# Two Mamba layers, an expert layer and a butterfly layer: the softplus parts summed on TensorE, and a ninth read-out on GpSimd

## The chip, the cores and the metric

The kernel runs on one core of a Trainium2 chip. The metric is the device time of one execution in microseconds, the median of several. The engines are called TensorE (PE in the profile), VectorE (DVE), ScalarE (ACT), GpSimd (POOL) and SyncE (SP, which only issues DMAs here).

## What is computed

`x` has 8 sequences of 512 rows of 256 numbers. Four sublayers follow one another, each added to `x` and normalised per row: a Mamba layer, a layer of 8 experts, a second Mamba layer, and a layer whose hidden transform is a butterfly. The change lies in the two Mamba layers. Cut to its core, one of them computes (D_INNER 512, D_STATE 16, causal convolution of 4 taps):

```python
xz = x @ in_proj_w.T;  x1, z = split(xz)
u = silu(conv(x1) + conv_b)
dt_low, Bv, Cv = split(u @ x_proj_w.T)
delta = softplus(dt_low @ dt_proj_w.T + dt_proj_b)
dA  = exp(delta[..., None] * A)               # A = -exp(A_log)
dBu = delta[..., None] * Bv * u[..., None]
h = dA[t] * h + dBu[t]                        # for every t
y[t] = sum_n h[:, n] * C[t, n]
out = (y + u * D) * silu(z) @ out_proj_w.T
```

## The kernel before

**Tiles and steps.** A batch is one sequence; `g` counts the 16 batches of both layers, `lay` is the layer, `b` the batch in it (B = 8). The 512 channels are C = 4 chunks of 128. In the scan a tile holds 32 channels times 4 groups of states on 128 partitions, and two states side by side in its 1024 columns. A batch has 32 steps: step s works on chunk c = s // 8, pair of states j = s // 4 % 2 and quarter s % 4. All engines walk the same 32 steps with a program of their own, each in its own order, and meet through semaphores.

**What a step is.** ScalarE: `decays` (L808) writes exp(delta * A) into one of two halves of the PSUM tile `ring` (two instructions at L825, a small one at L823); for step s it waits until step s-2 has been read, or, where that one belongs to GpSimd, scanned. GpSimd: `input_terms` (L564) writes delta * u * B into one of six buffers `dbu` (L579). VectorE: `scan` (L1392) runs the recurrence (L1398), then `read_out` (L1401) multiplies the states with C into `prod` (L1408). For the steps that `by_pool` (L282) names, now s % 4 == 1, the scan writes into `dbu`, and GpSimd does the read-out (L583, L591). GpSimd runs up to five steps ahead with its terms, so its read-out of step t is issued after its terms of step t+5.

**Sums.** TensorE's `state_sum` (L1139) adds the products of four steps into the PSUM bank `y[:, c % 2]`: sum n takes steps 4n to 4n+3 and is issued at TensorE's step 4n+5, ahead of all else of that step. Its first two waits are `pe.wait_ge(prod_made, dve_reads(last))` and `pe.wait_ge(pool_prod, pool_reads(last))`, where `last` is step 4n+3. `gate` (L1411) on VectorE reads the finished bank of a chunk and so frees it (`y_free`).

**The next batch.** Between the steps the engines prepare batch g+1, at steps given in tables written out by hand (L263 to L271): TensorE transposes x (`pre_T`), computes the projection (`pre_X`), the convolution (`conv`, L1082), at step 17 the x_proj product (`pre_xdbl`, L1093), at steps 18 and 19 the four dt products (`pre_dt`, L1100), and at steps 21 and 23 the output product of the batch before (`project`, L1121). ScalarE copies them; at step 16 it applies Silu to z (L801) and to u (L769), at step 18 it copies the x_proj result (L775), which waits for TensorE, at 20 and 21 it takes dt: |v| into `du` and max(v, 0) into `delta` (L782, L783), at 22 exp(-|v|) (L788), at 23 ln(1 + ...) over `du` (L792). Softplus is the sum `delta + du`.

**The addition.** `input_chunk` (L542) on GpSimd adds the two (L546) and multiplies the sum with u into `du` (L549), chunk 0 at step 28 of the batch before, chunks 1, 2 and 3 at steps 1, 8 and 15 of its own batch. SyncE stores both to memory (`store_chunk`) and loads them in the layout of the scan (`spread_chunk`) into `delta_rep` and `du_rep`. SyncE's queue keeps an order (`batch_inputs`, L381): chunk 1 comes behind the C rows, which wait for the read-outs of step 31 and before. In the first batch of each layer VectorE does the additions (L1487, L1491).

**Layer 1** also does, in its batches 0 to 3, the addition of the expert outputs for batches 4 to 7: on GpSimd a gather at step 5, on VectorE three-operand additions and statistics at step 15, on ScalarE a normalisation at step 24.

Of the kernel before, what the change touches and what calls it, by code (L numbers as in the profile page):

```python
# [5 lines left out]
ALU = mybir.AluOpType  # L6
# [10 lines left out]
def build(nc, hbm, out):  # L17
# [25 lines left out]
    with ctx:  # L43
# [3 lines left out]
        def sem(name):  # L47
            return ctx.enter_context(nc.semaphore(name))
# [41 lines left out]
        STEPS = GROUPS * Q  # L90
        DBU = 6
        PRODS = 2 * Q
        POOL_READ = (1,)
        SUM_LAG = 2
        with ExitStack() as own:
            def sb1(name, shape, dt=FP32):
# [98 lines left out]
        dt_ps, dt_sb, sp_exp, ln_ready = sem("dt_ps"), sem("dt_sb"), sem("sp_exp"), sem("ln_ready")  # L195
        ln_first = sem("ln_first")
        delta_ready, du_ready = sem("delta_ready"), sem("du_ready")
        dd_stored = [sem(f"dd_stored{c}") for c in range(C)]
        rep_loaded = [sem("rep_loaded0"), sem("rep_loaded1")]
        stack_made = sem("stack_made")  # L200
# [51 lines left out]
        def is_last(b):  # L252
# [11 lines left out]
                     out=(21, 21, 23, 23))  # L264
        ACT_AT = dict(z=(2, 2, 4, 4), xT=(6, 6), x=(8, 8, 13, 13), conv=(10, 11, 15, 16), u=16, xdbl=18,
                      dt=(20, 20, 21, 21), exp=22, ln=23, norm=31)
        DVE_AT = dict(gate=(18, 20, 27, 3), res=(23, 25), stats=26, expert=15)
        POOL_AT = dict(delta=(28, 1, 8, 15), norm=31, gather=5, expert=21)
        ACT_AT["expert"] = 24
        EARLY = 4  # L270
        PE_AT["gate"], ACT_AT["gate"] = (5, 7, 10), (6, 8, 12)  # L271

        NORMS = [("mamba", 0, b) for b in range(B)] + [("expert", 0, b) for b in range(EARLY)]
# [6 lines left out]
            return NORMS.index((kind, lay, b))  # L280

        def by_pool(t):  # L282
            return t % Q in POOL_READ

        def conv_count(g, c):

# [223 lines left out]
        def _(pool):  # L510
# [30 lines left out]

            def input_chunk(g, c):  # L542

                pool.wait_ge(ln_ready, g + 1)
                pool.wait_ge(u_ready, g + 1)
                nc.gpsimd.tensor_tensor(out=delta[:, c, :], in0=delta[:, c, :], in1=du[:, c, :],  # L546
                                        op=ALU.add).then_inc(delta_ready, 1)
                pool.wait_ge(delta_ready, C * g + c + 1)
                nc.gpsimd.tensor_tensor(out=du[:, c, :], in0=delta[:, c, :], in1=half(u, g)[:, c, :],  # L549
                                        op=ALU.mult).then_inc(du_ready, 1)  # L550

# [165 lines left out]
        def _(act):  # L717
# [72 lines left out]
            def delta_ln(g):  # L790
                act.wait_ge(sp_exp, g + 1)
                nc.scalar.activation(du[:, :, :], du[:, :, :], ACT.Ln, bias=1.0).then_inc(ln_ready, 1)  # L792

            def take_z(g, c):
                act.wait_ge(z_ps, C * g + c + 1)
                ge(act, out_ps, 2 * (g - 1))
                nc.scalar.activation(half(yz, g)[:, c, :], pj[:, c % 2, :], ACT.Copy).then_inc(z_sb, 1)
# [52 lines left out]
            def mamba(lay):  # L850
# [23 lines left out]
                for b in range(B):  # L874
                    g = b + lay * B
                    for s in range(STEPS):
# [6 lines left out]
                        if b < B - 1:  # L883
                            for k in range(K):
                                if s == ACT_AT["xT"][k]:
                                    pre_xT(g + 1, k)
                            for c in range(C):
                                if s == ACT_AT["x"][c]:
                                    take_x(g + 1, c)
                            for c in range(C):  # L890
                                if s == ACT_AT["conv"][c]:
                                    take_conv(g + 1, c)
                            if s == ACT_AT["u"]:
                                pre_u(g + 1)
                            if s == ACT_AT["xdbl"]:
                                pre_xdbl(g + 1, R)
                            for c in range(C):
                                if s == ACT_AT["dt"][c]:
                                    take_dt(g + 1, c)
                            if s == ACT_AT["exp"]:  # L900
                                delta_exp(g + 1)
                            if s == ACT_AT["ln"]:
                                delta_ln(g + 1)
                        if b and s == ACT_AT["norm"]:
                            normalise(b - 1, norm_no("mamba", lay, b - 1))
                        if not lay and b >= 2:
# [102 lines left out]
        def _(pe):  # L1009
# [45 lines left out]
            def first_spread(g):  # L1055

                lay = g // B
                for i in range(Q):
                    for k, t in enumerate((delta, du)):
                        if i == 0:  # L1060
                            pe.wait_ge((delta_ready, du_ready)[k], C * g + 1)
                        elif i == 1:
                            pe.wait_ge(dt_sb, C * (g + 1))
                        else:
                            pe.wait_ge((delta_copied, du_copied)[k], Q * lay + i - 1)
# [42 lines left out]
            def gate_Z(g, c):  # L1108
# [9 lines left out]
                                         start=(k == 0), stop=(k == K - 1))  # L1118
                i.then_inc(z_ps, 1)

            def project(g, i):  # L1121

                pe.wait_ge(y_free, C * (g + 1))
# [15 lines left out]
            def state_sum(g, n):  # L1139
# [5 lines left out]
                if j == 0:  # L1145
                    if n == 0 and g % B == 0:
                        pe.wait_ge(delta_copied, Q * (g // B + 1))
                        pe.wait_ge(du_copied, Q * (g // B + 1))
                    ge(pe, y_free, C * g + c - 1)
                    if c == 1 and 2 <= g < B:  # L1150
                        pe.wait_ge(lg_sb, g - 1)
                    pe.wait_ge(skip_made, C * (g // B + 1))
# [32 lines left out]
            def mamba(lay):  # L1185
# [13 lines left out]
                for b in range(B):  # L1199
                    g = b + lay * B  # L1200
                    for s in range(STEPS):
# [6 lines left out]
                        if b < B - 1:  # L1208
# [11 lines left out]
                            for c in range(C):  # L1220
                                if s == PE_AT["dt"][c]:
                                    pre_dt(g + 1, R, c)
                        if b:
                            for i in range(TT):
                                if s == PE_AT["out"][i]:
                                    project(g - 1, i)
# [164 lines left out]
        def _(dve):  # L1391
# [79 lines left out]
            def mamba(lay):  # L1471
# [10 lines left out]
                for c in range(C):  # L1482
                    if c < C - 1:
                        dve.wait_ge(ln_first, (C - 1) * lay + c + 1)
                    else:
                        dve.wait_ge(ln_ready, g + 1)
                    nc.vector.tensor_tensor(out=delta[:, c, :], in0=delta[:, c, :], in1=du[:, c, :],  # L1487
                                            op=ALU.add).then_inc(delta_ready, 1)
                    dve.wait_ge(delta_ready, C * g + c + 1)
                    dve.wait_ge(u_ready, g + 1)  # L1490
                    nc.vector.tensor_tensor(out=du[:, c, :], in0=delta[:, c, :], in1=half(u, g)[:, c, :],  # L1491
                                            op=ALU.mult).then_inc(du_ready, 1)
# [242 lines left out]
```

## Time and profile before

| | us |
|---|---|
| median of 3 runs | 2571.01 (2567.12 to 2572.83) |
| profiled execution | 2571.03 |
| its span | 2568.9 |
| VectorE busy | 1882.0 |
| GpSimd busy | 1875.4 |
| TensorE busy | 1852.4 |
| ScalarE busy | 1313.2 |

The eight batches of layer 0 run from about 50 to 920 us of the span, the experts to about 1400, the batches of layer 1 to about 2310, and then the last layer. A timeline row gives the start, the time from there to the end of the last instruction in the row, the engine and the line; "x3" is three instructions of one kind in a row, and the bracket at its end is the idle time of the engine before it and who ended it. A TensorE product of fp32 numbers has two records, so "x8" is four products.

### The profile page before, as it was taken

To read this page: it belongs to the slowest core of one execution; us is meant where nothing else is said; L and a number is where in the kernel's file an instruction comes from. 1 tells how busy PE (TensorE), PEld (TensorE's weight loads), DVE (VectorE), ACT (ScalarE), POOL (GpSimd) and SP (SyncE) were. 2 spreads that over 40 slices of the span, in tenths; PEclk is the share of its full clock that TensorE was granted. 3 is DMA by queue.
4 is the path that set the end of the run, shared out by engine and by line. 5 is a ranking of instruction groups with operands and counts; after the bars stand their busy time and mean duration, and the time that the engine had idled before them with its cause. 6 is when DMAs were issued, how large, how long until landed. Compare 5 with 4: busy or idle time off the path is not lost. (4 is left out here: it accounts for less than half of the span.)

```text
span 2568.9 us, 27931 instructions
## 1 busy us (share of the span) xinstructions
PE 1852.4 (72%) x8792; PEld 908.7 (35%) x8792; DVE 1882.0 (73%) x1463; ACT 1313.2 (51%) x2458; POOL 1875.4 (73%) x1018
## 2 busy tenths in 40 slices
PE   6766767677676443999995657676776767449997
PEld 2112222222222222888882111222222222116665
DVE  4999999999999962000035999999999999991222
ACT  5756667575666511222233565665756667442221
POOL 3999999999999927870004989999999999980000
PEclk9887978889797666999997868787787978669999
DMA  6664544635455235876534443536354544612000
GB/s 176 169 156 108 129 101 102 150 91 132 105 116 133 64 97 188 300 267 202 185 118 119 97 119 89 134 75 161 83 128 102 125 124 95 135 41 78 33 33 25
DMA packets 193376, 313.89 MB, mean 122 GB/s; under 512 B 32081, under 2 KB 83665, under 8 KB 190946
## 3 DMA queue, kind: packets, MB, share of 16 engines
q1 hardware_dynamic: 187010, 285.09, 43.3%
q0 software_dynamic: 6240, 27.27, 2.9%
q8 instruction: 62, 1.02, 0.2%
q14 instruction: 64, 0.52, 0.1%
HBM read 251.99 MB, written 56.10 MB: 120 GB/s over the span
## 5 line engine op out<-in xcount | busy, mean ns | idle before, releaser
L579 POOL TENSOR_TENSOR dbu<-du_rep,rows_bc 128x1024 f32<-128x1024 f32 x512 | 1193.5, 2358 | 96.4 <-DVE du_rep L1452 44.6
L1398 DVE TENSOR_TENSOR_SCAN ring<-ring,dbu 128x1024 f32<-128x1024 f32 x384 | 876.4, 2282 | 19.4 <-ACT ring L825 18.6
L825 ACT ACTIVATE ring<-delta_rep,a_neg 128x512 f32<-128x512 f32 (+1 forms) x1024 | 658.3, 674 | 0.8
L1408 DVE TENSOR_TENSOR prod<-ring,rows_bc 128x1024 f32<-128x1024 f32 x384 | 470.2, 1224 | 13.2
L1161 PE MATMUL y<-prod,stack 128*32 128x512 f32 x2048 | 333.1, 782 | 124.0 <-POOL prod L591 99.2
L823 ACT ACTIVATE ring<-zero_col 128x1 f32<-128x1 f32 x512 | 87.5, 171 | 588.8 <-DVE prod L1408 537.1
L591 POOL TENSOR_TENSOR prod<-dbu,rows_bc 128x1024 f32<-128x1024 f32 x128 | 301.7, 2357 | 22.7 <-DVE dbu L1398 22.6
L1398 DVE TENSOR_TENSOR_SCAN dbu<-ring,dbu 128x1024 f32<-128x1024 f32 x128 | 291.9, 2280 | 33.0 <-ACT ring L825 30.0
L1157 PE MATMUL y<-u,skip 32*32 32x512 f32 x512 | 106.2, 913 | 239.8 <-DVE prod L1408 208.0
L1601 DVE TENSOR_TENSOR yt<-pj,b 128x512 f32<-128x512 f32 x23 | 15.9, 692 | 329.2 <-PE pj L1291 329.2
L1089 PE MATMUL pj<-xs,taps 32*32 32x509 f32 (+3 forms) x1792 | 201.3, 591 | 9.3 <-ACT xs L757 9.3
L534 POOL TENSOR_SCALAR ve<-mv 128x4 f32<-128x4 f32 x32 | 7.3, 227 | 271.1 <-DVE mv L1461 269.8
L1117 PE MATMUL pj<-xT,w_in 128*128 128x512 f32 x256 | 145.4, 720 | 80.2 <-ACT x L834 57.8
L1161 PEld LDWEIGHTS y<-prod,stack 128*32 128x32 f32 x2048 | 66.1, 132 | 379.9 <-issue 343.7
L657 POOL DMA_INDIRECT yg<-y_sorted,dest x32 | 31.9, 998 | 214.1 <-DMA y_sorted<-yt 205.6
L1291 PE MATMUL pj<-w,hid 128*128 128x256 f32 x736 | 162.7, 379 | 0.0
L1291 PEld LDWEIGHTS pj<-w,hid 128*128 128x128 f32 x736 | 138.1, 190 | 17.9
L1105 PE MATMUL pj<-xd_row,w_dt 16*128 16x512 f32 (+1 forms) x112 | 85.6, 904 | 72.5 <-ACT delta L783 48.5
L1666 DVE TENSOR_TENSOR x<-x,pj 128x512 f32 x16 | 11.0, 688 | 160.1 <-PE pj L1370 160.1
L1078 PE MATMUL pj<-xT,w_in 128*128 128x512 f32 x224 | 109.7, 635 | 23.3 <-ACT xT L721 23.3
L937 ACT ACTIVATE hid<-ring,b 128x256 f32<-128x256 f32 x92 | 38.6, 471 | 167.7 <-PE ring L1278 167.7
L1134 PE MATMUL pj<-w_out,yz 128*128 128x256 f32 x512 | 122.6, 383 | 0.0
(198 smaller groups left out, 2569.1 us busy)
## 6 DMA issues: line engine op xcount, KB each, us to landing
delta_rep<-chunk_scratch SPq DMA_DIRECT2D x248, 256.0 KB, 4.5
du_rep<-chunk_scratch SPq DMA_DIRECT2D x248, 256.0 KB, 7.5
w<-in_W SPq DMA_DIRECT2D x46, 1024.0 KB, 5.6
rows_bc<-xdbl_scratch SPq DMA_DIRECT2D x256, 128.0 KB, 3.1
chunk_scratch<-delta SPq DMA_DIRECT2D x62, 256.0 KB, 2.1
chunk_scratch<-du SPq DMA_DIRECT2D x62, 256.0 KB, 2.4
bf_w<-in_up_w POOLq DMA_DIRECT2D x7, 1024.0 KB, 8.6
bf_w<-in_down_w POOLq DMA_DIRECT2D x7, 1024.0 KB, 7.3
```

What stands on the lines that cost most here:

```text
L579: nc.gpsimd.tensor_tensor(out=dbu[:, t % DBU, :, :], in0=du_rep[:, c % 2, i:i + 1, :].broadcast_to([P, 2, L]), in1=rows_bc[:, 0, 2 * j:2 * ...
L591: nc.gpsimd.tensor_tensor(out=prod[:, t % PRODS, :, :], in0=dbu[:, t % DBU, :, :], in1=rows_bc[:, 1, 2 * j:2 * j + 2, :], op=ALU.mult).the ...
L825: a = nc.scalar.activation(ring[:, s % 2, i, i:L], delta_rep[:, c % 2, q, i:L], ACT.Exp, scale=a_neg[:, c, q, 2 * j + i:2 * j + i + 1])
L1078: i = nc.tensor.matmul(pj[:, c % 2, :], w_in[:, k, c * P:(c + 1) * P], xT[:, k, :], start=(k == 0), stop=(k == K - 1))
L1089: i = nc.tensor.matmul(pj[rows, c % 2, k:L], taps[rows, c, PAD - k, :], xs[rows, c % 2, 0:L - k], start=(k == 0), stop=(k == PAD), tile_po ...
L1117: i = nc.tensor.matmul(pj[:, c % 2, :], w_in[:, k, DI + c * P:DI + (c + 1) * P], xT[:, k, :], start=(k == 0), stop=(k == K - 1))
L1134: m = nc.tensor.matmul(bank, half(yz, g)[:, c, i * P:(i + 1) * P], w_out[:, c, :], start=False, stop=(c == C - 1))
L1157: nc.tensor.matmul(y[rows, c % 2, :], skip[rows, c, :], half(u, g)[rows, c, :], start=True, stop=False, tile_position=(DL * q, DL * q))
L1161: m = nc.tensor.matmul(y[DL * q:DL * (q + 1), c % 2, :], stack[:, :], prod[:, (Q * n + q) % PRODS, i, :], start=False, stop=(j == PAIRS - ...
L1291: m = nc.tensor.matmul(banks[6 + s][:, r * D:(r + 1) * D], hid[:, f, r * P:(r + 1) * P], w2[:, s, f, :], start=(f == 0), stop=(f == FB - 1))
L1398: nc.vector.tensor_tensor_scan(out=term if by_pool(t) else decay, data0=decay, data1=term, initial=0.0, op0=ALU.mult, op1=ALU.add).then_in ...
L1408: nc.vector.tensor_tensor(out=prod[:, s % PRODS, :, :], in0=ring[:, s % 2, :, :], in1=rows_bc[:, 1, 2 * j:2 * j + 2, :], op=ALU.mult).then ...
```

## The change

- `by_pool` names a ninth step, s = 15, besides s % 4 == 1.
- `input_chunk` no longer adds. For every batch but the first of a layer, TensorE forms `delta + du` as two products with the identity in the bank `y[:, 1]` (`join_delta`, at its steps 24, 25, 26 and 28 of the batch before, at step 25 behind the sum), and ScalarE copies the bank over `delta` (`take_delta`, at its steps 24, 25, 27 and 28, after the decays). Each join waits for the copy before it; the first waits for ln and for the bank. ScalarE's copy waits for the join.
- GpSimd's multiplication (L549) waits for the copy; its steps move from 28, 1, 8, 15 to 29, 1, 6, 12.
- VectorE's `gate` of chunk 1 moves from step 20 to step 19.
- The sum that opens chunk 3 on TensorE, which uses the same bank, waits for the last copy.

```diff
-        POOL_READ = (1,)
+        POOL_READ, POOL_READ_TOO = (1,), (15,)
@@
-        DVE_AT = dict(gate=(18, 20, 27, 3), res=(23, 25), stats=26, expert=15)
-        POOL_AT = dict(delta=(28, 1, 8, 15), norm=31, gather=5, expert=21)
+        DVE_AT = dict(gate=(18, 19, 27, 3), res=(23, 25), stats=26, expert=15)
+        POOL_AT = dict(delta=(29, 1, 6, 12), norm=31, gather=5, expert=21)
+        PE_AT["delta"], ACT_AT["delta"] = (24, 25, 26, 28), (24, 25, 27, 28)
@@ def by_pool(t)
-            return t % Q in POOL_READ
+            return t % Q in POOL_READ or t % STEPS in POOL_READ_TOO
+        def later_chunks(g, c):
+            return C * (g - g // B - 1) + c + 1
@@ def input_chunk(g, c)
-                pool.wait_ge(ln_ready, g + 1)
+                pool.wait_ge(delta_made, later_chunks(g, c))
                 pool.wait_ge(u_ready, g + 1)
-                nc.gpsimd.tensor_tensor(out=delta[:, c, :], in0=delta[:, c, :], in1=du[:, c, :],
-                                        op=ALU.add).then_inc(delta_ready, 1)
-                pool.wait_ge(delta_ready, C * g + c + 1)
@@ ScalarE
+            def take_delta(g, c):
+                act.wait_ge(delta_ps, later_chunks(g, c))
+                nc.scalar.activation(delta[:, c, :], y[:, 1, :], ACT.Copy).then_inc(delta_made, 1)
@@ ScalarE, in the loop of the steps, behind exp and ln
+                            for c in range(C):
+                                if s == ACT_AT["delta"][c]:
+                                    take_delta(g + 1, c)
@@ TensorE
+            def join_delta(g, c):
+                if c:
+                    pe.wait_ge(delta_made, later_chunks(g, c - 1))
+                else:
+                    pe.wait_ge(ln_ready, g + 1)
+                    pe.wait_ge(y_free, C * (g - 1) + 2)
+                for k, t in enumerate((delta, du)):
+                    m = nc.tensor.matmul(y[:, 1, :], ident[:, :], t[:, c, :], start=(k == 0), stop=(k == 1))
+                m.then_inc(delta_ps, 1)
@@ def state_sum(g, n)
                     ge(pe, y_free, C * g + c - 1)
+                    if c == C - 1 and g % B < B - 1:
+                        pe.wait_ge(delta_made, later_chunks(g + 1, C - 1))
@@ TensorE, in the loop of the steps, behind the dt products
+                            for c in range(C):
+                                if s == PE_AT["delta"][c]:
+                                    join_delta(g + 1, c)
```

## Rows read from the trace of the kernel before

**Rows 1.** The page, busy us, share of the span and instructions.
```profile
PE 1852.4 (72%) x8792; PEld 908.7 (35%) x8792; DVE 1882.0 (73%) x1463; ACT 1313.2 (51%) x2458; POOL 1875.4 (73%) x1018
```

**Rows 2.** Waits, 150 to 811: us in total, times, longest us.
```profile
PE y L1161 <- POOL prod L591: 27.5, 7, 6.9
...
DVE dbu L1398 <- ACT ring L825: 19.0, 6, 4.0
...
DVE ring L1398 <- ACT ring L825: 6.0, 6, 1.0
```

**Rows 3.** Timeline of VectorE in the fourth batch of layer 0.
```profile
428.17 1.22 DVE L1408 TENSOR_TENSOR prod<-ring,rows_bc 128x1024 f32<-128x1024 f32 x1
432.39 2.29 DVE L1398 TENSOR_TENSOR_SCAN dbu<-ring,dbu 128x1024 f32<-128x1024 f32 x1 [2.99 <-ACT ring L825]
...
438.64 2.29 DVE L1398 TENSOR_TENSOR_SCAN ring<-ring,dbu 128x1024 f32<-128x1024 f32 x1
...
456.36 2.30 DVE L1398 TENSOR_TENSOR_SCAN ring<-ring,dbu 128x1024 f32<-128x1024 f32 x1 [1.00 <-ACT ring L825]
...
459.83 2.28 DVE L1398 TENSOR_TENSOR_SCAN dbu<-ring,dbu 128x1024 f32<-128x1024 f32 x1
```

**Rows 4.** Timeline of ScalarE in the same batch.
```profile
422.56 0.17 ACT L823 ACTIVATE ring<-zero_col 128x1 f32<-128x1 f32 x1 [0.97 <-DVE prod L1408]
...
427.79 1.91 ACT L769 ACTIVATE u<-u 128x2048 f32<-128x2048 f32 x1
...
455.03 1.30 ACT L825 ACTIVATE ring<-delta_rep,a_neg 128x512 f32<-128x512 f32 x2
```

**Rows 5.** Timeline of GpSimd in the same batch.
```profile
392.17 6.95 POOL L579 TENSOR_TENSOR dbu<-du_rep,rows_bc 128x1024 f32<-128x1024 f32 x3 [1.25 <-DMA du_rep<-chunk_scratch]
...
424.99 2.35 POOL L591 TENSOR_TENSOR prod<-dbu,rows_bc 128x1024 f32<-128x1024 f32 x1
427.48 9.29 POOL L579 TENSOR_TENSOR dbu<-du_rep,rows_bc 128x1024 f32<-128x1024 f32 x4
```

**Rows 6.** Timeline of TensorE in the same batch.
```profile
427.48 1.92 PE L1161 MATMUL y<-prod,stack 128*32 128x512 f32 x16 [3.22 <-POOL prod L591]
429.75 3.63 PE L1096 MATMUL pj<-u,w_x 128*48 128x512 f32 x8 [0.34 <-ACT u L769]
...
457.06 1.89 PE L1134 MATMUL pj<-w_out,yz 128*128 128x256 f32 x8
```

**Rows 7.** Groups by line, 300 to 700: busy us, mean ns, idle before.
```profile
L591 POOL TENSOR_TENSOR prod<-dbu,rows_bc 128x1024 f32<-128x1024 f32 x30 | 70.6, 2353 | 0.2 <-DVE dbu L1398 0.2
...
L546 POOL TENSOR_TENSOR delta<-delta,du 128x512 f32<-128x512 f32 x15 | 19.1, 1271 | 1.0 <-ACT du L792 1.0
...
L757 ACT ACTIVATE xs<-pj 128x512 f32<-128x512 f32 x14 | 7.5, 579 | 0.3 <-PE pj L1078 0.3
```

**Rows 8.** Timeline of TensorE in batch 5 of layer 1.
```profile
2041.62 3.64 PE L1161 MATMUL y<-prod,stack 128*32 128x512 f32 x16 [4.28 <-POOL prod L591]
2045.19 4.73 PE L1096 MATMUL pj<-u,w_x 128*33 128x512 f32 x8
```

**Rows 9.** Windows: PE, PEld, DVE, ACT, POOL busy, then PEclk (granted), DMA, GB/s.
```profile
427.00:431.00 4.00, 3.17 (x19) 0.91 (x20) 2.36 (x2) 3.96 (x5) 3.86 (x3) 1.00 1.06 208
...
441.00:450.00 9.00, 9.00 (x28) 1.81 (x28) 8.97 (x6) 8.67 (x16) 9.00 (x5) 0.50 0.00 1
450.00:459.00 9.00, 9.00 (x48) 7.64 (x48) 7.90 (x6) 7.60 (x10) 8.44 (x6) 1.00 0.35 117
```

**Rows 10.** Timeline of TensorE in the fourth batch, two projections of one chunk each.
```profile
410.76 3.68 PE L1078 MATMUL pj<-xT,w_in 128*128 128x512 f32 x8
```

**Rows 11.** Batches 0 to 3 of layer 1: one wait, one ScalarE timeline row.
```profile
ACT u L764 <- PE pj L1089: 31.6, 9, 6.2
...
1616.67 2.06 ACT L834 ACTIVATE x<-x,shift,rstd 128x256 f32<-128x256 f32 x4
```

More of the change, by code:

```diff
@@ L197, in build @@
         delta_ready, du_ready = sem("delta_ready"), sem("du_ready")
+        delta_ps, delta_made = sem("delta_ps"), sem("delta_made")
         dd_stored = [sem(f"dd_stored{c}") for c in range(C)]
@@ L1060, in first_spread @@
                         if i == 0:
-                            pe.wait_ge((delta_ready, du_ready)[k], C * g + 1)
+                            pe.wait_ge((delta_ready, du_ready)[k], C * (g, lay)[k == 0] + 1)
                         elif i == 1:
@@ L1488, in mamba @@
                                             op=ALU.add).then_inc(delta_ready, 1)
-                    dve.wait_ge(delta_ready, C * g + c + 1)
+                    dve.wait_ge(delta_ready, C * lay + c + 1)
                     dve.wait_ge(u_ready, g + 1)
```

## Prediction

> **What bounds the kernel now.** I read the busy shares first: VectorE and GpSimd are both busy 73% of the span [rows 1]. In the two Mamba layers the first two run almost without a gap, so the table cannot say which of them a saved microsecond would shorten. The waits say it. In six batches of layer 0, VectorE's scan waits for ScalarE's decays 12 times, up to 4.0 us, and not once for GpSimd; TensorE waits for a GpSimd read-out seven times, 27.5 us in all [rows 2]. VectorE is thus the engine that sets the length of a batch, with two stalls in it that ScalarE makes. The timeline of the fourth batch shows both: the scan of step 17 starts at 432.39 after 2.99 us of waiting, that of step 24 at 456.36 after 1.00 us [rows 3]. All times below are counted from that scan of step 17, as "+x".
>
> The first stall is a chain on ScalarE. The decays of step 16 start at 422.56 on the product of step 14, then come a table load and the two Silu passes (the second at 427.79), then the decays of step 17 [rows 4]. VectorE ended its product of step 16 at 429.4. GpSimd works ahead: it starts step 8 at 392.17 after waiting for a DMA, ends its read-out of step 13 at 427.34, and then makes four more terms without a pause, steps 19 to 22 [rows 5]. TensorE's sum of steps 12 to 15 waits 3.22 us for that read-out; behind it the x_proj product runs from 429.75 to 433.38, and the last `project` group ends at 458.95 [rows 6].
>
> **The ninth read-out, what it saves.** One read-out leaves VectorE per batch, 1.22 us as in rows 3, and one of 2.353 us comes to GpSimd; three of the four additions of 1.271 us (chunks 1 to 3) leave GpSimd ahead of step 17, and the fourth after it [rows 7]. GpSimd's load falls by 4 x 1.271 - 2.353 = 2.7 us per batch. But the product removed is that of step 15, and it lies between the product of step 14, from which ScalarE's chain starts, and the scan of step 17, where the chain ends. VectorE comes to step 17 1.15 us sooner and waits 1.15 us longer. In the nine batches with a 3 us stall there (batches 1 to 6 of layer 0, 4 to 6 of layer 1) the saving is nothing.
>
> The Trainium skill (Perfetto Trace Analysis, Identifying the Most-Contended Engine) tells to optimise first the engine with the highest occupancy. Here both such engines lose work, and by that rule the kernel gets faster; that is rival A.
>
> **What the ninth read-out costs.** TensorE's sum of steps 12 to 15 stands at its step 17, ahead of the x_proj product, and must now wait for the read-out of step 15. GpSimd issues that one only after its terms of step 20. From the end of the read-out of step 13: 0.14 + 2 x 2.33 (terms 19, 20) + 2.35 (read-out), less 1.34 (the addition that no longer stands between step 8 and here) = +5.8 us. It ends at 427.34 + 5.8 = 433.1, or +0.75, where TensorE got its last product at -5.05. Over the nine batches I take +1.0.
> From there the chain is serial: sum, x_proj product, ScalarE's copy of it (step 18, 0.57 us and 0.1 of latency), ScalarE's decays of step 19 (1.4 us). The scan of step 19 stood at 438.64, or +6.25 [rows 3]. The product needed 3.63 us and the sum 1.92 [rows 6]: ends at 1.0 + 0.15 + 1.92 + 3.63 + 2.1 = +8.8, 2.6 us late. That is the low end, with TensorE at full clock. It would have stood idle for 9 us by then. A nearby case is batch 5 of layer 1: after 4.28 us of waiting for GpSimd the same sum took 3.64 us and the same product 4.73 [rows 8]. The granted clock there and elsewhere after such gaps is the lower of its two levels: 0.50 in 441 to 450, after a gap of nearly 5 us, against 1.00 in 427 to 431 [rows 9]. With 3.64 + 4.73 the decays end at +11.5 and the scan of step 19 is 5.3 us late. I take this value, as its row is nearest. The high end, both at half clock (3.64 + 7.26), is 7.8 us.
> The Trainium skill (TensorE: Matmul & The Clock Gate, Why this matters for your kernels) warns of idle gaps between bursts; rows 9 agree, 0.50 after a gap.
>
> Behind it, ScalarE's dt, exp and ln steps follow one another and shift along: the scan of step 24 comes 18.1 us after the decays of step 19, which adds about 0.4 us to the stall of step 24. Nothing later absorbs the shift, since VectorE has no other idle time in the batch.
>
> **The join on TensorE and ScalarE.** A join is two matmuls of 128x512, and four such take 3.68 us, so 1.85 us [rows 10]; its copy from PSUM is like the xs copy, 0.58 us [rows 7]. ScalarE copies chunk 0 behind the decays of step 24. That ends at 456.33 [rows 4], but TensorE is at `project` until 458.95 [rows 6]. Without any shift from the chain above: join 1.85, copy 0.73, decays of step 25 1.39, gives 462.9, where the scan of step 25 started at 459.83 [rows 3]: 3.1 us late; with the average of the nine batches, in which `project` ends 2.1 us behind those decays, 2.5. The second join stands behind a sum of 1.92 us, so it ends 3.8 us after the first, and the decays of step 26 wait for its copy: another 1.5 us. The joins alone cost 4.0 us per batch. With ScalarE shifted by 5.3 us it is otherwise. From the last two dt products to the end of `project` TensorE worked 18 us on end, 441 to 459, of which the first nine at half clock because of the gap ahead of them [rows 9]. In the changed kernel x_proj and dt follow one another with smaller gaps. At full clock that work takes 13.5 us, starts at +13.9 and ends at +27.4, ahead of the decays of step 24 (+29.3), and both joins are hidden; at half clock as today it ends at +31.9, and the walk gives 2.9 + 1.5 = 4.4. I take 0.5, near the first. Joins 2 and 3 find room: scan and product of step 26 and the statistics cover them. At the start of a batch GpSimd waits for the copied chunk 0 some 5 us longer than today, and its read-out of step 29 then ends up to 0.9 us behind VectorE's product of step 31, from which the load of chunk 1 follows; 0.4 us for that.
>
> **Sum.** Nine batches: 5.3 (step 19) + 0.4 (step 24) + 0.5 (joins) + 0.4 (DMA) = 6.6, so 59 us. Three batches of layer 1 (1 to 3) have an expert addition at step 15 and no stall at step 17, so there 1.15 us is saved. Against it stands ScalarE's expert normalisation of 2.06 us at step 24, now behind the copy, which makes step 25 some 3.7 to 5.2 us late, and the multiplication moved to step 12, 1.3 us ahead of a read-out for which TensorE, ScalarE and VectorE wait already (ScalarE waits 31.6 us for TensorE's convolution in this stretch) [rows 11]: 4.5 each, 13.5 us. Batch 0 of layer 0 has the chain but no `project`: 3. Batch 0 of layer 1: 0. The last batch of each layer has nothing to prepare: 0. Total +75.5 us. The profiled execution took 2571.03 us (span 2568.9), equal to the median, so 2571 + 75.5 = 2646.5; I say 2646 us.
> Low end: 3.1 x 9 + 10 = 38, 2609 us. High end: 10.5 (5.3 + 0.4 + 4.4 + 0.4) x 9 + 18 + 5 = 117, 2688 us.
>
> **Rivals.**
> A: faster. The mechanism is the load itself: GpSimd, with 2.7 us less per batch, brings the read-out of step 15 early enough. The point is -1.6 (x_proj then ends within the 2.5 us that the decays of step 19 have to spare), 2.6 us sooner than I work out. Then joins must be hidden too, which needs `project` to end 4 us sooner. Gain between 1.15 x 4 + 2 x 0.5 = 5.6 us and, if the stall of step 17 shrank as well, 1.15 x 16 = 18 us: 2553 to 2565 us. For it: 73% on both engines. Against it: the stall rows. Chance 0.09.
> B: gain and small costs cancel, within 0.2% (5 us, about what a measurement here can tell from no change). 0.06.
> C: only one half bites. Joins alone: 4.0 x 9 + 12 = 48, 2619 us; the read-out alone 5.3 x 9 + 3 = 51, 2622 us. 0.15.
> D: both, as forecast, 2609 to 2688 us. 0.67.
> E: both, with the read-out of step 15 pushed later from batch to batch by late DMAs, above 2690 us. 0.03.
> Slower by over 0.2%: C, D and E, 0.85; same 0.06; faster 0.09. The range 2600 to 2690 holds C and D and leaves out 0.18.
>
> **What would show it.** Right: TensorE's wait for GpSimd at line 1161's sum grows to some 8 to 9 us per batch; ScalarE's x_dbl copy waits for TensorE in each of the nine batches; the scan of step 19 starts 3 to 8 us late; the stall at step 17 is 4.1 us in place of 3.0; ScalarE waits for TensorE before the first delta copy; GpSimd's busy time falls by about 40 us while it idles more. Wrong: the stall at step 17 stays at 3.0 or shrinks (the chain does not start at step 14), or the scan of step 19 does not wait (GpSimd runs further ahead than its row of step 8 says), or the batches keep their length.

## The result, and the profile after

The changed kernel takes 2667.86 us in the median of 4 runs (2666.41 to 2667.91), the kernel before beside it 2569.07 us (2565.54 to 2572.83). The ratio is 1.0386, with a 95% interval of 1.0369 to 1.0403: slower by 99 us. The forecast was slower, 2646 us, with a range of 2600 to 2690. Sign and range hold; the middle of the forecast is 22 us too low. One term, the joins, is 30 us too low by itself, and others that were too high hide a part of it.

The page, busy us and instructions, beside rows 1:

```profile
PE 1988.5 (75%) x9016; PEld 953.2 (36%) x9016; DVE 1865.0 (70%) x1447; ACT 1342.9 (50%) x2514; POOL 1842.9 (69%) x978
```

Both engines that were fullest have less work: VectorE 17 us, GpSimd 33 us. The time went into waiting. Batches 1 to 6 of layer 0 (162 to 869 us; rows 2 are the same six batches), us in total, times, longest:

```profile
PE y L1185 <- POOL prod L594: 59.1, 7, 9.0
DVE ring L1425 <- ACT ring L833: 43.2, 19, 5.1
ACT xd_row L778 <- PE pj L1107: 43.1, 6, 8.3
DVE dbu L1425 <- ACT ring L833: 39.1, 12, 4.8
...
ACT delta L800 <- PE y L1140: 34.3, 12, 4.5
```

L1185 is the sum, L1107 the x_proj product, L778 ScalarE's copy of it, L1140 the join, L800 the copy of a chunk. VectorE waits 82.3 us for decays where it waited 25.0 [rows 2]; less the 1.15 us that each of the six batches saves, that is 50 us more, and by the first scans of the batches these six became 51.5 us longer. TensorE's waits for GpSimd's read-outs rose from 27.5 to 59.1 us, and two waits are new in kind or size: ScalarE for the x_proj product (one per batch) and for the joins (two per batch).

VectorE's timeline of the fourth batch, answering to rows 3:

```profile
449.95 1.22 DVE L1435 TENSOR_TENSOR prod<-ring,rows_bc 128x1024 f32<-128x1024 f32 x1
455.45 2.29 DVE L1425 TENSOR_TENSOR_SCAN dbu<-ring,dbu 128x1024 f32<-128x1024 f32 x1 [4.28 <-ACT ring L833]
...
465.81 2.30 DVE L1425 TENSOR_TENSOR_SCAN ring<-ring,dbu 128x1024 f32<-128x1024 f32 x1 [4.03 <-ACT ring L833]
...
483.95 2.30 DVE L1425 TENSOR_TENSOR_SCAN ring<-ring,dbu 128x1024 f32<-128x1024 f32 x1 [1.42 <-ACT ring L833]
...
490.29 2.29 DVE L1425 TENSOR_TENSOR_SCAN dbu<-ring,dbu 128x1024 f32<-128x1024 f32 x1 [2.78 <-ACT ring L833]
494.06 2.30 DVE L1425 TENSOR_TENSOR_SCAN ring<-ring,dbu 128x1024 f32<-128x1024 f32 x1 [1.48 <-ACT ring L833]
```

These are the scans of steps 17, 19, 24, 25 and 26. The first stall has grown from 2.99 to 4.28 us: what the missing product of step 15 saves is waited out here. Steps 19, 25 and 26 had no stall. The increases are 0.14 (4.28 - 2.99 - 1.15), 4.03, 0.42, 2.78 and 1.48, together 8.85 us; the batch is 9.0 us longer.

TensorE in the same stretch (rows 6 before):

```profile
456.05 3.64 PE L1185 MATMUL y<-prod,stack 128*32 128x512 f32 x16 [9.00 <-POOL prod L594]
459.62 4.25 PE L1107 MATMUL pj<-u,w_x 128*48 128x512 f32 x8
464.55 1.98 PE L1116 MATMUL pj<-xd_row,w_dt 16*128 16x512 f32 x4 [0.68 <-ACT xd_row L778]
468.42 3.75 PE L1116 MATMUL pj<-xd_row,w_dt 16*128 16x512 f32 x4 [1.89 <-ACT delta L786]
472.09 1.93 PE L1181 MATMUL y<-u,skip 32*32 32x512 f32 x8
473.95 3.64 PE L1185 MATMUL y<-prod,stack 128*32 128x512 f32 x16
...
484.73 1.89 PE L1156 MATMUL pj<-w_out,yz 128*128 128x256 f32 x8
486.46 1.02 PE L1140 MATMUL y<-delta,ident 128*128 128x512 f32 x2
```

and GpSimd's read-outs of steps 13 and 15, with two terms between them (rows 5 before):

```profile
446.47 2.33 POOL L594 TENSOR_TENSOR prod<-dbu,rows_bc 128x1024 f32<-128x1024 f32 x1
...
453.56 2.34 POOL L594 TENSOR_TENSOR prod<-dbu,rows_bc 128x1024 f32<-128x1024 f32 x1
```

The second ends at 455.90, or +0.45 from the scan of step 17; over the nine batches +0.6 on average (forecast +1.0). TensorE waits 9.00 us for it and starts 0.15 us later, the sum takes 3.64 us, the product 4.25. ScalarE gets it here, and later meets the joins:

```profile
463.90 0.59 ACT L778 ACTIVATE xd_row<-pj 48x512 f32<-48x512 f32 x1 [7.17 <-PE pj L1107]
...
482.62 1.30 ACT L833 ACTIVATE ring<-delta_rep,a_neg 128x512 f32<-128x512 f32 x2
488.38 0.60 ACT L800 ACTIVATE delta<-y 128x512 f32<-128x512 f32 x1 [4.46 <-PE y L1140]
...
492.15 0.60 ACT L800 ACTIVATE delta<-y 128x512 f32<-128x512 f32 x1 [1.89 <-PE y L1140]
```

ScalarE stands still for 4.46 us in front of the first copy, with the decays of step 25 behind it in its queue. TensorE is at `project` until 486.62 and only then comes to the join. Where the clock stood meanwhile (columns as in rows 9):

```profile
456.00:464.00 8.00, 7.82 (x24) 1.74 (x24) 5.75 (x4) 0.82 (x3) 7.81 (x4) 0.69 0.00 0
464.00:472.00 8.00, 5.56 (x8) 1.77 (x8) 6.16 (x4) 7.96 (x16) 6.17 (x3) 0.73 0.04 9
472.00:478.00 6.00, 6.00 (x26) 1.27 (x26) 5.93 (x5) 5.77 (x10) 4.66 (x2) 0.50 0.00 0
478.00:487.00 9.00, 9.00 (x42) 7.73 (x42) 7.51 (x5) 5.87 (x7) 4.74 (x3) 1.00 0.23 60
```

From 472 to 478, in the sum of steps 16 to 19, the granted clock was 0.50, the lower level, as before the change, although the gap ahead of the last two dt products had shrunk from 4.7 to 1.9 us.

### The profile page after: what moved, and what is told of

It reads as the page before. It is cut to its first block and busy times, and to the rows that moved or that the text cites. A ratio compares the mean times of both kernels' runs of the same rounds, so it can differ in the third digit from the quotient of the medians.

```text
span 2666.0 us, 28393 instructions
## 1 busy us (share of the span) xinstructions
PE 1988.5 (75%) x9016; PEld 953.2 (36%) x9016; DVE 1865.0 (70%) x1447; ACT 1342.9 (50%) x2514; POOL 1842.9 (69%) x978
## 5 line engine op out<-in xcount | busy, mean ns | idle before, releaser
L1425 DVE TENSOR_TENSOR_SCAN ring<-ring,dbu 128x1024 f32<-128x1024 f32 x368 | 839.8, 2282 | 82.7 <-ACT ring L833 82.3
L1185 PE MATMUL y<-prod,stack 128*32 128x512 f32 x2048 | 349.4, 816 | 189.2 <-POOL prod L594 178.2
L1435 DVE TENSOR_TENSOR prod<-ring,rows_bc 128x1024 f32<-128x1024 f32 x368 | 450.5, 1224 | 12.7
L1425 DVE TENSOR_TENSOR_SCAN dbu<-ring,dbu 128x1024 f32<-128x1024 f32 x144 | 328.4, 2281 | 84.3 <-ACT ring L833 84.3
L594 POOL TENSOR_TENSOR prod<-dbu,rows_bc 128x1024 f32<-128x1024 f32 x144 | 339.7, 2359 | 21.9 <-DVE dbu L1425 21.9
L1185 PEld LDWEIGHTS y<-prod,stack 128*32 128x32 f32 x2048 | 67.3, 135 | 459.6 <-issue 434.1
L1181 PE MATMUL y<-u,skip 32*32 32x512 f32 x512 | 108.0, 927 | 163.6 <-DVE prod L1435 100.5
L1128 PE MATMUL pj<-xT,w_in 128*128 128x512 f32 x256 | 154.2, 758 | 71.2 <-ACT x L842 52.4
L1128 PEld LDWEIGHTS pj<-xT,w_in 128*128 128x128 f32 x256 | 59.6, 245 | 177.0 <-issue 141.5
L552 POOL TENSOR_TENSOR du<-delta,u 128x512 f32<-128x512 f32 x56 | 71.5, 1276 | 74.1 <-ACT delta L800 74.0
```

Source lines behind the costliest of these rows:

```text
L594: nc.gpsimd.tensor_tensor(out=prod[:, t % PRODS, :, :], in0=dbu[:, t % DBU, :, :], in1=rows_bc[:, 1, 2 * j:2 * j + 2, :], op=ALU.mult).the ...
L1128: i = nc.tensor.matmul(pj[:, c % 2, :], w_in[:, k, DI + c * P:DI + (c + 1) * P], xT[:, k, :], start=(k == 0), stop=(k == K - 1))
L1181: nc.tensor.matmul(y[rows, c % 2, :], skip[rows, c, :], half(u, g)[rows, c, :], start=True, stop=False, tile_position=(DL * q, DL * q))
L1185: m = nc.tensor.matmul(y[DL * q:DL * (q + 1), c % 2, :], stack[:, :], prod[:, (Q * n + q) % PRODS, i, :], start=False, stop=(j == PAIRS - ...
L1425: nc.vector.tensor_tensor_scan(out=term if by_pool(t) else decay, data0=decay, data1=term, initial=0.0, op0=ALU.mult, op1=ALU.add).then_in ...
L1435: nc.vector.tensor_tensor(out=prod[:, s % PRODS, :, :], in0=ring[:, s % 2, :, :], in1=rows_bc[:, 1, 2 * j:2 * j + 2, :], op=ALU.mult).then ...
```

## The experiments

Theory: two orders of issue cost the time. (1) On TensorE the sum that waits for the ninth read-out stands ahead of x_proj, on which ScalarE and then VectorE depend. (2) On ScalarE the copy stands ahead of the decays and waits for a join behind `project`. Rivals: the added work itself on ScalarE and TensorE, the full GpSimd, and the clock.

**One half at a time.** The kernel before with only the ninth read-out:

```diff
-        POOL_READ = (1,)
+        POOL_READ, POOL_READ_TOO = (1,), (15,)
@@ def by_pool(t)
+            return t % Q in POOL_READ or t % STEPS in POOL_READ_TOO
```

> The kernel before with the ninth read-out (step 15) on GpSimd and nothing else: the additions stay on GpSimd at steps 28, 1, 8, 15. Theory (order): TensorE's sum of steps 12 to 15 stands ahead of the x_proj product and waits for GpSimd; the read-out of step 15 ends 1.3 us later than in the changed kernel (the addition is still ahead of it), so the scan of step 19 waits some 5 us in each of nine batches, no stall at steps 25 and 26. 5.9 x 9 plus about 8 in the others: +60 us, 2629 us (2610 to 2645). Rival (load): only the engines' loads count; VectorE has 1.2 us less and GpSimd 2.4 us more per batch, GpSimd has room: 2551 to 2571 us.

Measured 2632.24 us, ratio 1.0245 (1.0228 to 1.0262). The changed kernel with only the joins:

```diff
-        POOL_READ, POOL_READ_TOO = (1,), (15,)
+        POOL_READ, POOL_READ_TOO = (1,), ()
```

> The changed kernel without the ninth read-out: the four joins on TensorE and copies on ScalarE alone. Theory (order): the first join stands behind the project group of the batch before, so ScalarE's copy and with it the decays of step 25 come 2.5 us late, those of step 26 1.5 us: 4 us in nine batches, 4 to 5 in batches 1 to 3 of layer 1, no stall at step 19: +50 us, 2619 us (2605 to 2632). Rival (load): ScalarE gets 4 x 0.58 = 2.3 us of 109 more and TensorE 7.4, both have idle time, GpSimd loses 5.1: 2571 us or less. The two halves together make 110 where the whole change made 99, since a late ScalarE gives TensorE time.

Measured 2619.39 us, ratio 1.0193 (1.0176 to 1.0210). The theory gave 2629 and 2619; the load rival would have had both at or below 2571. Alone the halves cost 64 and 51 us, together 99: they overlap, but by 16 us, not by the 23 that my own figures amount to (51 and 48 of rival C, less 75.5). With the read-out alone the scan of step 19 waits 4.2 to 6.4 us in the nine batches, those of steps 25 and 26 do not wait, and that of step 24 waits 1.3 us. Its row in the fourth batch:

```profile
477.31 2.30 DVE L1398 TENSOR_TENSOR_SCAN ring<-ring,dbu 128x1024 f32<-128x1024 f32 x1 [1.30 <-ACT ring L825]
```

With the joins alone batches 2 to 6 of layer 0 show stalls of 1.7 us at step 25, 1.48 at step 26, and 1.41 at step 24. So its time was met in part by luck: 2.5 us had been expected at step 25, and the rise of 0.4 at step 24 was not in that theory.

**TensorE's order at step 17.** The changed kernel, x_proj first:

```diff
+                        if b < B - 1 and s == PE_AT["xdbl"]:
+                            pre_xdbl(g + 1, R)
                         if t >= STEPS * lay * B and t % Q == 0:
                             state_sum(t // STEPS, t % STEPS // Q)
...
-                            if s == PE_AT["xdbl"]:
-                                pre_xdbl(g + 1, R)
```

> The changed kernel, with TensorE's x_proj product issued ahead of the sum of steps 12 to 15 at its step 17. Nothing is added or left out. Theory: the x_proj product no longer waits for GpSimd, the stall at step 19 (3 to 5 us) goes, those at 25 and 26 stay or grow a little: -4 us in nine batches, about 2625 us (2612 to 2640). Rival (clock): the loss comes from TensorE at the lower clock after its idle time; the idle time stays, the sum and what follows stay slow, and less than half of the 4 us comes back: 2650 us or more.

Measured 2615.18 us, ratio 1.0184 (1.0167 to 1.0201), 10 us better than expected. Not an instruction was taken away, GpSimd's read-out of step 15 ends no sooner than it did (+0.8 in the fourth batch, +0.45 before), and 53 us are gone. In batches 1 to 6 ScalarE's wait for the product falls from 43.1 to 14.1 us, and no scan of step 19 waits:

```profile
ACT xd_row L778 <- PE pj L1107: 14.1, 6, 2.7
```

So (1) is shown: the order, not the read-out's work, makes the stall. More came back than expected because `project` ends sooner as well: the stall of step 25 falls from 2.3 to 1.4 us, averaged over the nine batches.

**Later copies.** The changed kernel with the joins and copies later, the first two copies by two steps:

```diff
-        PE_AT["delta"], ACT_AT["delta"] = (24, 25, 26, 28), (24, 25, 27, 28)
+        PE_AT["delta"], ACT_AT["delta"] = (25, 26, 27, 28), (26, 27, 28, 29)
```

> The changed kernel, with the joins at TensorE's steps 25, 26, 27, 28 and ScalarE's copies at 26, 27, 28, 29 (before: 24, 25, 26, 28 and 24, 25, 27, 28). Theory: TensorE is through with project and the first join when ScalarE comes to the copy, so the stalls at steps 25 and 26 (3.8 us together) go and step 19 stays: 3.8 x 9 + 4 x 3 + 1: -47 us, about 2620 us (2610 to 2635). Rival: the stall only moves to steps 27 to 30, or GpSimd, which gets chunk 0 later, comes late with the first terms of the next batch: above 2650 us.

Measured 2692.29 us, ratio 1.0481 (1.0463 to 1.0498). The expectation of 2620 us was wrong: the rival's mechanism won. The stalls at steps 25 and 26 did go, in every batch; but GpSimd's multiplication of chunk 0 waits for the copy, and GpSimd lost its lead. The fifth batch of layer 0 on four timelines. GpSimd:

```profile
496.51 1.27 POOL L552 TENSOR_TENSOR du<-delta,u 128x512 f32<-128x512 f32 x1 [8.11 <-ACT delta L800]
...
520.65 2.34 POOL L594 TENSOR_TENSOR prod<-dbu,rows_bc 128x1024 f32<-128x1024 f32 x1
```

TensorE:

```profile
523.14 2.63 PE L1185 MATMUL y<-prod,stack 128*32 128x512 f32 x16 [4.18 <-POOL prod L594]
```

ScalarE:

```profile
542.12 0.60 ACT L849 ACTIVATE yg<-y 128x512 f32<-128x512 f32 x1 [5.98 <-PE y L1195]
```

VectorE:

```profile
544.04 2.30 DVE L1425 TENSOR_TENSOR_SCAN ring<-ring,dbu 128x1024 f32<-128x1024 f32 x1 [4.73 <-ACT ring L833]
```

In the first of these rows GpSimd has idled 8.1 us; its read-out of step 29 ends at 522.99 and TensorE's sum waits for it; what stands behind the sum comes late, ScalarE waits 5.98 us for a transpose, and the scan of step 7 4.73 us. In the last three full batches of layer 1 the same delay shows at step 16 instead, some 5 us. It is the same mechanism as with the read-out of step 15, at another place.

**Both orders mended.** x_proj first, and the second half of `project` behind the second join instead of ahead of the first:

```diff
-                     out=(21, 21, 23, 23))
+                     out=(21, 21, 25, 25))
```

> x_proj ahead of the sum at TensorE's step 17, and the second half of project moved from step 23 to 25, behind the second join; joins and copies at the steps of the changed kernel. Theory: the first join ends at +24.0, before ScalarE comes to its copy (+24.4), the second at +27.8; with nothing in the way of the copies the stalls at steps 25 and 26 go as well: 2615 - 3 x 9 - 10 = 2578 us (2570 to 2590). Rival: the copies' own time on ScalarE is what costs, 2.3 us per batch: 2605 us or more.

Measured 2575.02 us, ratio 1.0020 (1.0010 to 1.0029). All joins, all copies and the ninth read-out are in it, and 93 of the 99 us are gone; against the run with x_proj first, moving the half of `project` took 40 us off. In batches 2 to 6 of layer 0 the scans wait at steps 17 (4.3 us) and 24 (1.4) alone. The waits of batches 1 to 6:

```profile
DVE dbu L1425 <- ACT ring L833: 26.2, 6, 4.8
...
ACT delta L800 <- PE y L1140: 24.7, 18, 1.9
...
DVE ring L1425 <- ACT ring L833: 9.2, 6, 2.1
```

ScalarE still waits for joins, but for 1.9 us at most and in its spare time. In batches 2 to 6 the added work of ScalarE and TensorE costs nothing but the 0.4 us of step 24. The 6 us that are left in the whole are a balance: batches 0 and 1 of layer 0 are 1.9 and 2.2 us longer than before, batches 1 and 2 of layer 1 are 4.5 and 2.7 us shorter. This shows (2): in the fourth batch the first join now ends 0.6 us before ScalarE has done the decays of step 24.

**The rest.** The same with VectorE's gate of chunk 1 back at its old step:

```diff
-        DVE_AT = dict(gate=(18, 19, 27, 3), res=(23, 25), stats=26, expert=15)
+        DVE_AT = dict(gate=(18, 20, 27, 3), res=(23, 25), stats=26, expert=15)
```

> As the run with x_proj first and project split, and VectorE's gate of chunk 1 back at step 20. Theory: at step 19 the gate (0.68 us) stands ahead of the product of step 20 from which ScalarE's exp and ln chain starts, so the stall at step 24 is 1.41 in place of 1.0; at step 20 it stands behind it. 0.4 us in 14 batches: 2575 - 6 = 2569 us (2565 to 2572). Rival: the 0.4 us belong to the added copies: 2575 us.

Measured 2568.85 us, ratio 0.9999 (0.9989 to 1.0009): the stall of step 24 is back at 1.0 us, and the kernel equals the one before. The fourth batch:

```profile
458.89 2.30 DVE L1425 TENSOR_TENSOR_SCAN ring<-ring,dbu 128x1024 f32<-128x1024 f32 x1 [0.96 <-ACT ring L833]
```

The 6 us between the two runs belong to the moved gate, an edit that I had not costed.

**The clock.** Seven products of 128x512 into `pj[:, 0]` while TensorE waits for the read-out of step 15:

```diff
+                        if b < B - 1 and s == PE_AT["xdbl"]:
+                            pe.wait_ge(conv_sb, C * (g + 1) + 3)
+                            for _ in range(7):
+                                nc.tensor.matmul(pj[:, 0, :], ident[:, :], w_in[:, 0, 0:L], start=True, stop=True)
```

> The changed kernel, and in the idle time of TensorE ahead of its sum of steps 12 to 15 seven products of 128x512 into a bank that nobody needs then; no result changes. Theory: the late read-out is the cause and the clock enlarges it; with the filler the sum takes 1.9 in place of 3.5 us and x_proj 3.6, so the stall at step 19 falls from about 4 to 2.6 us and the whole by 8 to 18 us: 2654 us (2648 to 2662). Rival: the lower clock has no part in the time of the chain: 2668 us or a little more.

Measured 2645.73 us, ratio 1.0293 (1.0277 to 1.0309). Some 6 us of added products per batch (7 x 0.92, rows 10) make the kernel 22 us faster, more than the upper end that I gave. Its trace is of the slowest of the four executions (2654.7 us), so it shows the gain only in part. In three of the nine batches the sum behind the filler takes 1.92 us and the scan of step 19 waits 1.5 to 1.7; in the other six the sum takes 2.9 to 3.5 us. In batches 2 and 4 of layer 0, where step 19 waits 4.7 us, the read-out of step 15 itself ends 0.8 to 0.9 us later than in the changed kernel. Two more products ahead of the third dt product:

```diff
+                                    if c == 2:
+                                        pe.wait_ge(y_free, C * g + 1)
+                                        for _ in range(2):
+                                            nc.tensor.matmul(y[:, 0, :], ident[:, :], w_in[:, 0, 0:L], start=True, stop=True)
                                     pre_dt(g + 1, R, c)
```

> The run filled, and two more such products, into y[:, 0] ahead of the third dt product, where TensorE waits 1.9 us for ScalarE. Question: is it the lower clock of the dt products and the sum of steps 16 to 19 (3.75 and 1.93 + 3.3 us, twice their time at full clock) that keeps project so late that the joins are not hidden? If so, these take 1.9, 1.1 and 1.9 us, project ends some 4 us sooner, and the stalls at steps 25 and 26 (2.4 and 1.5 us) go but for a remainder: 2646 - 35 = 2610 us (2605 to 2630). If the clock stays low all the same, because of the dt products themselves, the 1.7 us of filler only delay them: 2646 to 2660 us.

Measured 2637.4 us, ratio 1.0261 (1.0246 to 1.0277): 8 us off in place of 35, between the ranges of the two answers. Its trace holds both. TensorE from the second filler on, in batch 3 (the fourth) of layer 0 and in batch 5:

```profile
461.57 2.96 PE L1253 MATMUL y<-w_in,ident 128*128 128x512 f32 x4
464.47 3.78 PE L1116 MATMUL pj<-xd_row,w_dt 16*128 16x512 f32 x4
468.18 1.93 PE L1181 MATMUL y<-u,skip 32*32 32x512 f32 x8
470.04 3.21 PE L1185 MATMUL y<-prod,stack 128*32 128x512 f32 x16
...
694.25 3.52 PE L1253 MATMUL y<-w_in,ident 128*128 128x512 f32 x4
697.70 2.09 PE L1116 MATMUL pj<-xd_row,w_dt 16*128 16x512 f32 x4
699.72 1.06 PE L1181 MATMUL y<-u,skip 32*32 32x512 f32 x8
700.71 1.92 PE L1185 MATMUL y<-prod,stack 128*32 128x512 f32 x16
```

and the windows over the skip product and the sum in each:

```profile
468.00:473.00 5.00, 5.00 (x25) 0.79 (x24) 4.82 (x3) 4.66 (x8) 4.08 (x2) 0.53 0.00 0
...
699.00:703.00 4.00, 4.00 (x28) 0.98 (x27) 3.97 (x3) 3.97 (x8) 3.61 (x2) 1.00 0.01 2
```

The instructions are the same. At 0.53 `project` ends 2.2 us behind the decays of step 24, and the scans of steps 25 and 26 wait 2.27 and 1.48 us. At 1.00 it ends 0.2 us ahead of them, step 25 does not wait and step 26 waits 1.39. The batches take 116.3 and 113.2 us. The other batches divide in the same way. In batches 1, 5 and 6 of layer 0 the sum takes 1.92 us and step 25 does not wait; in the other six of the nine it takes 3.1 to 3.6 us and step 25 waits 2.1 to 2.7. In batch 6, where `project` ends 1.6 us ahead of the decays of step 24, step 26 does not wait either. So the lower clock is what kept `project` too late for the first join to be hidden; for the second, full clock was enough only where ScalarE was late as well. That two products did not prevent the lower clock in most batches is shown too. Why the level fell in one batch and not in the other stays open.

**Another step for the ninth read-out.** The kernel before with that of step 26:

```diff
-        POOL_READ = (1,)
+        POOL_READ, POOL_READ_TOO = (1,), (26,)
```

> The kernel before with a ninth read-out on GpSimd, but that of step 26 in place of 15, additions unchanged. Theory: step 26 lies in a stretch of VectorE without a stall of ScalarE's, and GpSimd's read-out ends about when TensorE, which is idle there, starts the sum of steps 24 to 27 anyway. So the 1.15 us per batch show in the time: 2571 - 18 = 2553 us (2548 to 2562). GpSimd's later read-outs of steps 9 and 13 in the next batch can take a part back. Rival: GpSimd is as full as VectorE (107 of 109 us), and 2.4 us more on it make it the bound: 2575 us or more.

Measured 2568.69 us beside 2569.36 before, ratio 0.9995 (0.9985 to 1.0004): no change. Both expectations miss. GpSimd does not become the bound, but its later read-outs take back most of what is saved: that of step 13 ends at -3.0 and no longer at -5, x_proj starts as late as +0.8, and ScalarE waits for it in all six batches, 21.7 us in place of 5.4. VectorE's stalls come to 30.5 us, where rows 2 have 25.0, against 6.9 us of work saved. The rest goes in batches 2 and 3 of layer 1, 1.3 and 3.3 us longer than before, with a stall of 3.1 to 3.2 us at step 12. Batches 1 to 6 of layer 0:

```profile
ACT xd_row L775 <- PE pj L1096: 21.7, 6, 4.2
...
DVE dbu L1398 <- ACT ring L825: 18.3, 6, 3.3
...
DVE ring L1398 <- ACT ring L825: 12.2, 11, 1.3
```

With joins, the split `project` and the read-out of step 26:

```diff
-        POOL_READ, POOL_READ_TOO = (1,), (15,)
+        POOL_READ, POOL_READ_TOO = (1,), (26,)
-                     out=(21, 21, 23, 23))
+                     out=(21, 21, 25, 25))
```

> The changed kernel with project split as in the run before and the ninth read-out at step 26 in place of 15; x_proj stays behind the sum. Theory: no stall at step 19, none at 25 and 26, the read-out saves 1.15 us per batch, GpSimd has 2.7 us less: 2578 - 18 = 2560 us (2550 to 2572), against 2571 before. Rival: as there, the copies cost 2.3 us per batch by themselves: 2580 us or more.

Measured 2568.14 us beside 2569.36, ratio 0.9996 (0.9988 to 1.0005). In batches 2, 4 and 6 of layer 0 the period is 108.0 us, in 1, 3 and 5 110.1 to 110.5, with a stall of 4.8 us at step 17: with less work on VectorE the path of the DMA of chunk 1, GpSimd's read-out of step 9, TensorE's sum and convolution and ScalarE's Silu comes last. The multiplication of chunk 3, moved to step 12, lies on it. That was the reading; the next run changes it, together with the gate:

```diff
-        DVE_AT = dict(gate=(18, 19, 27, 3), res=(23, 25), stats=26, expert=15)
-        POOL_AT = dict(delta=(29, 1, 6, 12), norm=31, gather=5, expert=21)
+        DVE_AT = dict(gate=(18, 20, 27, 3), res=(23, 25), stats=26, expert=15)
+        POOL_AT = dict(delta=(29, 1, 6, 15), norm=31, gather=5, expert=21)
```

> The run with project split and the read-out of step 26, with the gate at step 20 and GpSimd's multiplication of chunk 3 back at step 15 in place of 12. Theory: in that run every second batch took 110.1 in place of 108.0 us, since the chain DMA of chunk 1, GpSimd's read-out of step 9, TensorE's sum, convolution, ScalarE's Silu had become longer than VectorE's work; with the multiplication behind the read-out of step 9 it is 1.3 us shorter. Gate 0.4 us. Batches of 107.6 to 108.8 us: 2568 - 14 x 1.0 = 2554 us (2550 to 2564). Rival: the DMA of chunk 1, which follows VectorE's step 31, sets the pace by itself: 2563 us or more.

Measured 2558.77 us beside 2569.33, ratio 0.9958 (0.9945 to 0.9970): faster than both kernels, by 10.6 us against the one before. The periods of batches 2 to 6 of layer 0 are 107.6 to 107.9 us, all with stalls of 3.0 and 1.0 us at steps 17 and 24, the saving in full. Only batch 1 (109.1) is longer. The run does not separate its two edits. VectorE's waits in batches 1 to 6:

```profile
DVE dbu L1425 <- ACT ring L833: 19.5, 6, 4.5
...
DVE ring L1425 <- ACT ring L833: 6.1, 7, 1.0
```

That is 25.6 us, as in rows 2, with a product less per batch. The same without the ninth read-out:

```diff
-        POOL_READ, POOL_READ_TOO = (1,), (26,)
+        POOL_READ, POOL_READ_TOO = (1,), ()
```

> The run with the read-out of step 26, but without a ninth read-out: joins, copies, split project, gate at step 20, multiplication of chunk 3 at step 15. Theory: timed like this the joins cost nothing and by themselves bring nothing, since VectorE and ScalarE set the batch: 2569 us (2563 to 2573); the gain of 10 us over the kernel before is the read-out's, and it shows only where GpSimd has lost the additions (without that it was 0). Rival: the lighter GpSimd is itself the gain, through earlier DMAs in batches 1 to 3 of layer 1: 2560 us.

Measured 2573.89 us beside 2568.87, ratio 1.0018 (1.0009 to 1.0027), 5 us above the middle of the expectation and 1 us above its range: the joins by themselves bring nothing and cost about 5 us. Batches 2 to 6 have the old period of 108.87 us. The read-out of step 26 is worth 15 us here, and nothing on the kernel before. My reading is that it needs the room on GpSimd that the joins make: in batches 1 to 6 of layer 0 the read-out of step 13 ends at -5.4 to -6.2 in the run of 2558.77 us, at -2.9 to -3.4 in that of 2568.69 us. The split `project` and the other steps of the multiplications differ between the two kernels as well, and no run takes them apart.

## Why the prediction was right, and where it was off

- **VectorE sets the batch, ScalarE's stalls with it; the saving at step 15 is worth nothing in the nine batches.** Right. The stall of step 17 went from 2.99 to 4.28 us (4.1 forecast).
- **The sum ahead of x_proj waits for GpSimd, and the chain reaches the scan of step 19.** Right in each link, and shown by the change of order. The size: 5.3 us taken; in the nine batches 2.7 to 5.1, 3.9 on average. The read-out ended 0.4 us sooner than worked out, and batch 5 of layer 1 [rows 8] was a dear case: of the 4.73 us that x_proj took there, most batches needed 3.6 to 4.3.
- **0.4 us at step 24.** The number is right (1.42 in place of 1.00), but by luck: another cause is enough for it. With the read-out alone, where ScalarE is shifted and the gate is at step 20, the stall is 1.3, so the reason given is worth 0.3. With the joins alone, where ScalarE is not shifted and the gate is at step 19, it is 1.41, and with the gate back at step 20 it is 1.0. The gate at step 19 stands ahead of the product of step 20, and the prediction left this edit without a price.
- **The joins: "I take 0.5, near the first".** This is the step that failed. Measured are 2.3 us at step 25 and 1.5 at step 26, 3.8 on average over the nine batches, so 9 x 3.3 = 30 us too little. I had worked out both ends, 0 and 4.4 us, and took the one in which the smaller gap ahead of the dt products keeps TensorE at full clock. The measured windows show 0.50 in the sum behind them. The value near 4.4, with the row of before that showed that clock [rows 9], was the nearer one. The walk itself held: in batch 6 of layer 0 of the twice filled kernel `project` ends 1.6 us ahead of the decays of step 24, and neither join costs anything.
- **0.4 us for the DMA of chunk 1.** Not seen: in the fourth batch the read-out of step 29 ends at +60.4, with VectorE's product of step 31.
- **The other batches.** Batches 1 to 3 of layer 1 came to 2.8, 4.2 and 4.8 us (4.5 each forecast), batch 0 of layer 0 to 5.7 (3), batch 0 of layer 1 to 2.3 (0): without `project` the joins still cost something, 1.2 us at step 26 in the one and 2.1 at steps 25 and 26 in the other, which I had left out.
- In sum: 77 us for the nine batches (59 forecast), 12 for the three (13.5), 8 for the two first ones (3), 97 us between the spans.
- **Rival A** (faster by the load). It had the kernel at 2553 to 2565 us. The Trainium skill (Perfetto Trace Analysis, Identifying the Most-Contended Engine) tells to optimise the engine with the highest occupancy first. Both such engines did lose work, and the time rose by 99 us, so in this case the measurement decides against that rule as a forecast. The same load put behind other steps gave 2558.8 us, which is in that rival's interval, though by another way than it named.
- **Rival C**: the halves alone measured 2619.4 and 2632.2 us; it had 2619 for the joins and 2622 for the read-out.
- **A sign** that was off: GpSimd's busy time falls by 33 us, not by about 40. The ninth read-out is in all 16 batches, the additions leave only 14 of them.

## What to carry to other kernels

Where every engine works through a list in order, a moved operation is paid at the first instruction that stands behind its consumer, not at the consumer: list, for each new wait, what is queued behind it and who needs that first. Here a wait of 9 us on an engine with idle time cost 4 us per batch, and swapping two entries of one queue took that cost away. A saving on the bounding engine counts only if it does not lie between the start and the end of a chain that this engine waits out anyway; a ninth read-out was worth nothing at step 15 in the batches with the 3 us stall, and one at step 26 was worth 15 us in the timed kernel with the joins.

## What the runs showed of the hardware

TensorE's clock entered the result more than I had allowed. Behind a 9 us wait the sum took 3.64 us in the fourth batch, in place of 1.92 (it had already taken 3.64 in the fifth batch of the kernel before, behind 4.2 us), and filling the wait with seven useless products made the kernel 22 us faster. The Trainium skill (TensorE: Matmul & The Clock Gate, Why this matters for your kernels) tells to avoid idle gaps between bursts of matmuls; these runs agree, as the filled kernel shows. More surprising was that a gap of 1.9 us, with the dt products (16 rows of the array in use) ahead of it and behind it, also was followed by the lower level: 0.50 in 472 to 478 us. And with the same instructions the level was 0.53 in one batch and 1.00 in another of the same execution, worth 3 us of batch length. A chain through TensorE that is costed at full clock after such work should be given both prices.
